# Four batches of attention and feed-forward: batches 0 and 1 attended together, feed-forwards 2 and 3 together, in place of a loop that overlaps one with the next

## The edit

The loop is gone and every pass is written out. The tiles of batches 0 and 1 are made in one scores phase that takes a pair of each in turn, with two sets of attention buffers, and their mix phases are interleaved by hand. Passes 2 and 3 are as before, but over feed-forwards 0 and 1, and those feed-forwards have two PSUM banks where they had four, so that a hidden product waits for the GELU of the product two before it. Feed-forwards 2 and 3 follow together, four banks each. The weights are not split any more: a DMA copies them to a staging buffer in memory and another brings them in as fp32r, and ScalarE adds up their low half-words for the branch. The gates come out of the latent query product, and reach all rows of a head through a small store and a load that repeats them. Several input arrays are joined into one, and the residual buffers are one per batch.

The diff, cut to its core:

```diff
+LANE = (0, 1, 0, 0)
+BEFORE = (None, None, 0, 2)
+REGION = (0, 0, 0, 1)
+FTURN = (0, 1, 2, 0)
+ORDER = ([(0, k) for k in range(NT)] + [(1, k) for k in range(NT)]
+         + [(b, k + i) for k in range(NT, NSC, 2) for b in (0, 1) for i in range(2)]
+         + [(2, k) for k in range(NSC)] + [(3, k) for k in range(NSC)])
+BOTH = range(2 * NT, 2 * NSC)
+RING = (3, 0, 1, 2)
...
-        sbank = [bank[i] for i in (0, 1, 6, 7)]
-        fbank = bank[4:8]
-        last_bank = [bank[i] for i in (0, 1, 2, 3)]
-        last_pair = [(bank[4], bank[5]), (bank[6], bank[7]), (bank[0], bank[1]), (bank[2], bank[3])]
+        misc = [(bank[6], bank[7]), (bank[4], bank[5]), (bank[6], bank[7]), (bank[6], bank[7])]
+        rem_bank = [bank[0], bank[3], bank[0], bank[0]]
+        fb = [(bank[4], bank[5])] * 2 + [bank[4:8], bank[0:4]]
+        def sbank(t):
+            return bank[RING[t % 4]]
...
+            pool.dma_start(wstage, wff).then_inc(stage_in, 16)
...
+            pool.wait_ge(stage_in, 16)
+            pool.dma_start(w[:, :].bitcast(F32).rearrange("p (i c) -> p i c", i=NCHECK), wstage.rearrange("(i p) c -> p i c", p=P)).then_inc(ff_in, 16)
...
+                low_halves = w[:, NPART * i:NPART * (i + 1)].bitcast(mybir.dt.uint16)[:, 0::2]
+                nc.scalar.activation(lowjunk, low_halves, ACT.Copy, accum_out=lowsum[:, i:i + 1]).then_inc(low_sum, 1)
...
+                for i, t in enumerate(("tl", "tr")):
+                    rows = NGATE * b + i * (D // HD)
+                    half = gstage[rows:rows + D // HD, :]
+                    sp.dma_start(of(b, t)[:, :], half.unsqueeze(1).to_broadcast([D // HD, HD, S])).then_inc(gates_in, 16)
...
+            for t in BOTH:
+                row_max(t)
+                if t >= BOTH[3]:
+                    transpose(t - 3)
+                if t == BOTH[-3]:
+                    remote_norm(0)
+            for t in BOTH[-3:]:
+                transpose(t)
+            largest_of_partitions()
+            gate_remote(0)
+            set_flag()
+            remote_norm(1)
+            combine(0)
+            pool_tokens(2)
+            gate_remote(1)
+            residual(0)
+            combine(1)
+            normalise(0, 0, x1_ready)
+            spread_latents(2)
+            residual(1)
+            split_x1(0)
...
+                    pe.wait_ge(hl_ready[n][r], turn(f, KC))
+                banks = fb[f]
+                if len(banks) == 2:
+                    if j < 2 and n == 1:
+                        pe.wait_ge(g1_ready[r], turn(f, j + 2) + 1)
+                    if j >= 2:
+                        pe.wait_ge((g1_ready, g2_ready)[n][r], turn(f, j - 2) + 1)
+                elif n == 1:
+                    pe.wait_ge(g1_ready[r], turn(f, j) + 1)
+                product(banks[j % len(banks)], 2 + KC * n, [(hh(f, n)[:, m, :], hl(f, n)[:, m, :]) for m in range(KC)], P * j, low,
+                        (h1_full, h2_full)[n][r])
...
-            scores_phase(0, False, False)
-            pe.wait_ge(r_in, 16 * NR_IN)
-            mix_phase(0, True, False, False)
+            shift(7)
+            for t in BOTH:
+                i = t - BOTH[0]
+                if i % 2 == 0:
+                    scores_of_two(t)
+                if i >= 2:
+                    shift(t - 2)
+                if 2 <= i < 6:
+                    transpose_latent(0, i - 2)
+                if i == 7:
+                    latent_values(0)
+                if 8 <= i < 12:
+                    transpose_latent(1, i - 8)
+            pe.wait_ge(r_in, 16 * 5)
+            shift(BOTH[-2])
+            latent_values(1)
+            shift(BOTH[-1])
+            pe.wait_ge(low_max, 1)
+            pe.wait_ge(rem_rec, 1)
+            nc.tensor.transpose(bank[7][0:1, 0:P], lowmost[:, :], c("ident")).then_inc(low_turned, 1)
+            remote(0)
+            queries(2)
+            pe.wait_ge(low_max, 2)
+            local_den(0)
+            local_num(0)
+            keys(2)
+            remote(1)
+            local_den(1)
+            local_num(1)
+            latents(2)
+            latent_queries(2)
+            out_projection(0)
+            values(2)
+            transpose_x1(0)
+            out_projection(1)
+            latent_scores(at(2, 0))
...
-                with pe.Fori(1, B - 1) as b:
-                    scores_phase(b, True, low)
-                    mix_phase(b, True, True, low)
-                scores_phase(B - 1, True, low)
-                mix_phase(B - 1, False, True, low)
+                scores_phase(2, 0, low)
+                mix_phase(2, True, 0, low)
+                scores_phase(3, 1, low)
+                mix_phase(3, False, 1, low)
 
                 for j in range(KC):
-                    first_layer(B - 1, j, last_pair[j][0], last_pair[j][1], None, low)
-                hidden_last(0, fbank, low)
-                hidden_last(1, last_bank, low)
-                last_layer(B - 1, fbank[0])
+                    for f in (2, 3):
+                        half = 2 * (j % 2)
+                        if f == 3 and j < 2:
+                            pe.wait_ge(p_ready, len(ORDER))
+                            pe.wait_ge(rem_gated, 4)
+                        first_layer(f, j, fb[f][half], fb[f][half + 1], j - 2 if j >= 2 else None, low)
+                for n in range(2):
+                    for f in (2, 3):
+                        if n == 0:
+                            pe.wait_ge(h_ready[REGION[f]], turn(f, KC))
+                        for j in range(KC):
+                            hidden(f, n, j, low)
+                for f in (2, 3):
+                    last_layer(f)
```

More of the change, by code:

```diff
@@ L9 @@
+import math
 from contextlib import ExitStack
@@ L46 @@
 NCONST = _at
-NHELD = CONST["wmask"][0]
+NHELD = CONST["chunk"][0]
+WEIGHT = {}
+_at = 0
+for _name, _n in (("q", D), ("qT", D), ("k", D), ("gate", 2), ("gq", LD), ("gates", NGATE), ("gk", LD), ("gv", LD), ("v", D)):
+    WEIGHT[_name] = (_at, _at + _n)
+    _at += _n
+NWEIGHT = _at
 NLN = NT + 6
@@ new lines, in layer @@
+        ff_shapes = (("th", [P, S], F32), ("uu", [P, S], F32), ("h32a", [P, KC, S], F32), ("h32b", [P, KC, S], F32), ("hh0", [P, KC, S], F32R),
+                     ("hl0", [P, KC, S], F32R), ("hh1", [P, KC, S], F32R), ("hl1", [P, KC, S], F32R))
+        size = sum(4 * math.prod(shape[1:]) for _, shape, _ in att_shapes)
+        used = sum(4 * math.prod(shape[1:]) for _, shape, _ in ff_shapes)
+        with ExitStack() as held:
+            att = [{name: held.enter_context(nc.sbuf_tensor(f"{name}_{i}", shape, dt)) for name, shape, dt in att_shapes} for i in range(2)]
@@ new lines, in layer @@
+        ff = [None, None]
+        ff[1] = {name: sb(f"{name}_f1", shape, dt) for name, shape, dt in ff_shapes}
+        sb("between", [P, (size - used) // 4])
+        ff[0] = {name: sb(f"{name}_f0", shape, dt) for name, shape, dt in ff_shapes}
+        sb("beyond", [P, (size - used) // 4])
+        for i in range(2):
+            att[i]["q32"] = att[i]["plT"][:, 0, :]
+            att[i]["oT"] = att[i]["hs"][:, 0, :]
+            att[i]["vs"] = att[i]["remn"][:, :].rearrange("p (t e) -> p t e", t=NT)
@@ new lines, in layer @@
+        xT_in, x_in = [sem(f"xT_in{b}") for b in range(B)], [sem(f"x_in{b}") for b in range(B)]
+        gates_ready, scales_ready, prep_pool, routs_zero, plat_zero, vbd_zero, lane_zero = (sem(n) for n in (
+            "gates_ready", "scales_ready", "prep_pool", "routs_zero", "plat_zero", "vbd_zero", "lane_zero"))
+        low_sum, low_max, low_turned, low_flag = (sem(n) for n in ("low_sum", "low_max", "low_turned", "low_flag"))
+        full = {n: sem(n + "_full") for n in ("q", "k", "gq", "gk", "gv", "v", "wg", "rt", "rnum", "rden", "rem", "num", "den", "out", "xt")}
@@ L162, in c, with wt, turn @@
             return cst[first:rows, a:e]
-        def first(b):
-            return isinstance(b, int) and b == 0
+        def wt(name, upto=None):
+            a, e = WEIGHT[name][0], WEIGHT[upto or name][1]
+            return ws[:, a:e]
         def lats(k):
             return LPT * (k + 1)
-        NW_IN, NM_IN, NR_IN, NF_IN = 6, 3, 5, 7
+        def turn(f, j=0):
+            return KC * FTURN[f] + j
+        NF_IN = 3
         block = ctx.enter_context(nc.Block())
@@ L212, in _ @@
+            residuals(0)
+            residuals(1)
+            replicate_gates(0)
+            tokens(2)
+            replicate_gates(1)
+            residuals(2)
+            sp.wait_ge(low_sum, NCHECK)
+            residuals(3)
+            replicate_gates(2)
+            tokens(3)
+            store(0)
+            replicate_gates(3)
+            store(1)
+            store(2)
+            store(3)
+            sp.wait_ge(out_st, 16 * B)
         @block.gpsimd
@@ L301, in _, with exp @@
+            for t in range(4 * NG):
+                add_halves(t)
+            inv_std(0, 0)
+            inv_std(1, 0)
+            scores_phase(2, 0)
+            mix_phase(2, 0)
+            scores_phase(3, 1)
+            mix_phase(3, 1)
```

(197 more changed lines are left out.)

900 lines of the change are left out of this document (383 added, 517 removed).

## The computation

```python
Q, K, V = x @ wq, x @ wk, x @ wv                      # 16 heads of 8
local = local_window_attn(Q, K, V)                    # windows of 32, keys of this window and the one before
GQ = x @ wgq                                          # 8 latent heads of 8
GK, GV = pool_to_latents(x @ wgk), pool_to_latents(x @ wgv)   # 64 latents, means of 8 tokens
rem = softmax(mask(GQ @ GK.T / sqrt(8))) @ GV @ r_out_w
gl, gr = sigmoid(Q . gate_local), sigmoid(Q . gate_remote)    # one of each per token and head
x = layernorm(x + (gl * local + gr * rem) @ w_out)
h = silu((x @ w1.T) * s1) * ((x @ w2.T) * s2)         # 128 -> 512
h = gelu((h @ h1.T) * sh1)                            # 512 -> 512
h = gelu((h @ h2.T) * sh2)                            # 512 -> 512
x = layernorm(x + (h @ w3.T) * s3)                    # 512 -> 128
```

## The kernel as it stood

| what | value |
|---|---|
| time, median of 3 runs | 293.1 us (289.9 to 293.91) |
| time of the profiled execution | 292.98 us |
| its span, first to last instruction | 291.1 us |
| mean granted TensorE clock | 0.894 |
| TensorE matmul busy | 227.4 us (78%) |
| VectorE busy | 168.6 us (58%) |
| ScalarE busy | 132.3 us (45%) |
| GpSimd busy | 93.7 us (32%) |

### Its profile

One profiled execution on the slowest core, in us unless ns is written; L12 is line 12 of the kernel. 1 busy time (PEld: TensorE's weight loads), 2 busy tenths in 40 slices (PEclk: granted clock), 3 DMA queues, 4 the chain that ended last, 5 costly groups with the idle time before them and its releaser, 6 DMA issues.

```text
span 291.1 us, 7947 instructions
## 1 busy us (share of the span) xinstructions
PE 227.4 (78%) x3418; PEld 155.2 (53%) x3433; DVE 168.6 (58%) x307; ACT 132.3 (45%) x252; POOL 93.7 (32%) x109
## 2 busy tenths in 40 slices
PE   2973766574658889999769889999878879869870
PEld 0342541152346645677647644777664467757660
DVE  1531537997403788763434798553768894275404
ACT  2223766017304764478124671685376451162530
POOL 5535863002001254350132470720534553003101
PEclk9996866599755899999966999999999999988997
DMA  5592000002000000010020000010010000000101
GB/s 151 145 365 63 2 2 1 2 2 73 2 5 2 2 6 0 2 36 2 6 74 5 2 2 2 0 38 0 5 39 2 2 2 0 0 2 0 36 0 36
DMA packets 7412, 8.14 MB, mean 28 GB/s; under 512 B 1072, under 2 KB 5760, under 8 KB 7376
## 3 DMA queue, kind: packets, MB, share of 16 engines
q1 hardware_dynamic: 6528, 4.64, 5.5%
q0 software_dynamic: 848, 2.96, 3.0%
HBM read 6.54 MB, written 1.05 MB: 26 GB/s over the span
## 4 chain that ended last, share of the span: by engine, by line
PE 52%; DVE 19%; ACT 9%; issue 9%; DMA 4%; POOL 2%; SPq 2%; POOLq 0%; ACTq 0%; DVEq 0%
PE bank L709 14%; PE bank L690 9%; PE bank L751 5%; PE bank L741 5%; DVE rrec L541 5%; PE bank L699 3%; DMA s3b<-s 3%; PE bank L674 3%; PE bank L767 2%; PE bank L684 2%; DVE rrec L555 2%; ACT ploc L313 2%; DMA gka<-const 2%; ACT th L347 2%; ACT wraw L385 2%
## 5 line engine op out<-in xcount | busy, mean ns | idle before, releaser
L255 POOL TENSOR_TENSOR hl<-wraw,hh 128x512 fp32r<-128x512 f32 x24 | 31.6, 1325 | 80.1 <-ACT hh L351 80.1
L503 DVE TENSOR_REDUCE nmax<-bank 128x8 fp32r<-128x512 f32 (+3 forms) x48 | 29.5, 621 | 43.3 <-PE bank L690 35.7
L709 PE MATMUL bank<-hh,whi 128*128 128x512 f32 x96 | 40.6, 423 | 2.1 <-POOL hl L255 2.1
L709 PE MATMUL bank<-hl,whi 128*128 128x512 f32 x96 | 37.7, 393 | 0.0
L385 ACT ACTIVATE wraw<-bank,scol 128x512 f32<-128x512 f32 x32 | 21.2, 686 | 25.2 <-PE bank L709 17.3
L239 POOL TENSOR_TENSOR veps<-var,eps 128x4 f32<-128x4 f32 x8 | 2.1, 268 | 89.7 <-DVE var L491 89.7
L690 PEld LDWEIGHTS bank<-k,qx 32*32 32x32 f32 x2048 | 23.9, 116 | 12.0 <-issue 12.0
L313 ACT ACTIVATE ploc<-bank 128x512 f32<-128x512 f32 x32 | 19.1, 598 | 23.6 <-PE bank L699 21.6
L690 PE MATMUL bank<-k,qx 32*32 32x64 f32 x2048 | 27.3, 252 | 2.6 <-issue 2.6
L351 ACT ACTIVATE hh<-wraw 128x512 fp32r<-128x512 f32 x32 | 19.9, 630 | 11.5 <-DVE wraw L520 6.2
L262 POOL TENSOR_TENSOR hs<-pT 128x256 f32<-128x256 f32 x32 | 22.8, 736 | 7.1 <-DVE pT L510 7.1
(11 more groups left out here) (120 smaller groups left out, 419.4 us busy)
## 6 DMA issues: line engine op xcount, KB each, us to landing
xTs<-xT SPq DMA_DIRECT2D x4, 256.0 KB, 3.1
xs<-x SPq DMA_DIRECT2D x4, 256.0 KB, 2.9
wraw<-h1T POOLq DMA_DIRECT2D x1, 1024.0 KB, 6.2
wraw<-h2T POOLq DMA_DIRECT2D x1, 1024.0 KB, 8.6
out<-yo SPq DMA_DIRECT2D x4, 256.0 KB, 2.6
pT<-const SPq DMA_DIRECT2D x1, 512.0 KB, 3.9
cst<-const SPq DMA_DIRECT2D x1, 302.0 KB, 3.0
wraw<-w1T POOLq DMA_DIRECT2D x1, 256.0 KB, 8.4
```

Of the source, the lines that this page charges most:

```text
L255: nc.gpsimd.tensor_tensor(hl[n][:, j, :], h32[n][:, j, :], hh[n][:, j, :].bitcast(F32), ALU.subtract).then_inc(hl_ready[n], 1)
L503: nc.vector.tensor_reduce(nmax[:, k, :], ps[:, 0:UB * n].rearrange("p (u n) -> p u n", n=n), AX.X, ALU.max, negate=True).then_inc(max_read ...
L709: last = nc.tensor.matmul(ps[:, :], wt, xt, start=(m == 0), stop=(m == len(terms) - 1))
```

## Measured

Slower: a run takes 5.7% more time than it did.

The changed kernel takes 308.97 us (median of 4 runs, 308.56 to 309.93) against 293.02 us for the kernel before on the same chip (4 runs): a ratio of 1.057, 95% interval 1.049 to 1.065. The profiled execution took 309.22 us, its span is 307.4 us and the mean granted clock 0.865. The forecast was 271 us. Medians and ranges are over all runs of a kernel; the ratios leave out runs of the slower state that the chip shows for any kernel.

A forecast was written before the change was run, and what follows sets the result against it. TensorE was taken to bound the scores and VectorE the mixing, with one pass of some 60 us dropped. Stages of 26, 39, 36, 58, 48 and 62 us made 269 us of span, plus about 2: 271 us, range 260 to 282.

The forecast's parts named there:

- The idea behind the sum: Whole kernel: drops one full stage of some 60 us, paid for by doubling the content of both thin ends; 269 us span.
- Start, 26 us forecast: Opening loads and projections: 19.4 us before, a second batch adds about 7, so 26 us.
- its sentence on how it could fail: Slower case, 0.02: score tiles stay loop-bound, weight staging holds up loads, VectorE's chains don't interleave; adds 20, 5, 8; 304 us.
- Scores, 39 us forecast: Score tiles of batches 0 and 1: TensorE's 19.0 us for one; two without weight-split waits about 39, to 65.
- Mixing, 36 us forecast: Mixing of batches 0 and 1: VectorE bounds it at about 36 us, one remote reciprocal hidden, weight checks gone; to 101.
- The two passes, 58 and 48 us forecast: Attention 2 over feed-forward 0: 60.2 less gate products and evacuations, 58; attention 3 over feed-forward 1: 49.8 less a little, 48.
- the "little": Pass of batch 3 over feed-forward 1: the 49.8 us of before, less a little, gives 48 us.
- The end, 62 us forecast: Feed-forwards 2 and 3 together after the last pass: about 62 us.
- the forecast's four terms: Last two feed-forwards: TensorE 24.4 us twice, about 3 filling the pipe, 3 for VectorE's first-layer products, tail about 8.

## Afterwards

### Why the prediction was wrong

The forecast was 271 us, a gain of 22 us; the kernel took 309.0 us, 16 us more than before. Its stages were the right ones, and every one of them came out longer than its term. In sum 38 us of span were missed: start 10, scores 8, mixing 8, the pass of batch 2 4, the pass of batch 3 4, the last two feed-forwards 4.

**The main cause: the order moves work, and saves none.** The idea behind the sum was that a full pass of some 60 us goes and that its attention and its feed-forward slip into the idle time of two thin stages. The removed pass was among the best filled parts of the kernel, with TensorE busy 55.8 of 61.8 us, so the step that failed is to book it as 60 us gone. With the rest of the change kept and the copy of the weights issued behind the opening loads, the old order (batch 0 alone, batches 1 to 3 each over a feed-forward, feed-forward 3 alone) takes 292.2 us (0.997 of the kernel before) and the new order 301.7 us (1.040): the order alone costs about 4%, and 11.5 us between the two traces. (The old order has its check of the weights two tiles later there; with the check where it was, ScalarE stood 9.4 us waiting for the late weights and the kernel took 295.3 us, 1.019, which still leaves 2% to the order.) The other part of the loss is the early copy of the weights, see the next paragraph. In the two traces the pass of 62.1 us came back as 8.8 us in the start, 29.0 us in scores and mixing and 28.0 us in the feed-forwards, 65.8 us together, of which TensorE works 50.1 us. The reading of the waits is that a second attention beside an attention waits for the same engine at the same places, above all for VectorE's norm: TensorE waits 3.7 us for it in the kernel before, where batch 0 is alone, 8.1 and 5.2 us with two batches side by side, and not at all in the passes with a feed-forward, which has other work for TensorE there. TensorE's idle time by the two spans went up, from 63.7 us before to 77.8 us, where the forecast needed it to fall to about 40 (269 less 229).

**Start, 26 us forecast, 36.0 measured.** The projections of the second batch were a little low (7 us forecast, 8.8 us more between the two traces with the late copy). Missed was the weight copy from memory to memory, which the change puts ahead of the opening loads: the constants took 12.3 us to land for 3.0, and TensorE stood 11.8 us. With that copy issued behind the opening loads the kernel took 301.7 us instead of 309.0, and the stage 28.2 us. The forecast put this at nothing, and at 5 us only in its sentence on how it could fail. The Trainium skill, "DMA: Bandwidth & Descriptors", section "Queues, rings and completion order", says that each transfer engine takes turns between the queues that have work for it, a packet at a time; by that rule a large copy from another queue slows small loads without being ahead of them in any queue, and the trace agrees, with 12.3 us against 4.1 us once the copy comes later.

**Scores, 39 us forecast, 47.4 measured.** TensorE's work was forecast as 39 us, twice its busy time for one batch and a little, and is 39.7 us. The step that failed is to take busy time for the length of the stage: with 16 tiles side by side TensorE is still not busy for 7.7 us (10.4 us with 8 tiles before, the waits for the weight split among them), 3.5 us of it behind exponentials. The clock is no better than before (0.71 in both), so the work isn't faster either.

**Mixing, 36 us forecast, 44.4 measured.** That VectorE's chain sets this stage was right: with the four reciprocals of batches 0 and 1 made copies the kernel took 302.6 us and the stage 38.4 us. Its work is 30.9 us, less than the 36 us of the forecast; the stage holds 13.5 us beside it, 8.5 us in which VectorE waits for products of TensorE, and the branch at the end. A chain that crosses engines at each step was added up from one engine's durations alone.

**The two passes, 58 and 48 us forecast, 61.9 and 51.7 measured.** The forecast took the length of each pass from its own row of before. But the pass of batch 2 now follows the emptiest stage, and its window from 126 to 142 us has a granted clock of 0.50. In the old order with the same details, the pass of batch 2 follows a full one and takes 55.95 us at a clock of 1.00; in the new order with the late copy 63.43 us at 0.86. In both orders the first pass behind the thin stages takes 62 to 63 us, so that leaving one pass out saves a later one, of 56 to 60 us by the traces of the old order, where the forecast in effect booked the 62 us of the first. The pass of batch 3 took 51.7 us at a clock of 0.97 and 49.8 and 49.4 us at 1.00 in the two kernels with the late copy, so the "little" that it should lose is not there. Extra matmuls in the idle time ahead of the pass of batch 2 raised the clock there from 0.64 to 0.91 and left the 0.50 of 126 to 142 us in the run that was traced; an idle stretch stayed between (TensorE busy 2.6 of 8 us), so what sets the clock here is open.

**The end, 62 us forecast, 66.1 measured.** TensorE's 48.5 us are the forecast's 2 x 24.4. Its idle time is 17.6 us where 14 were allowed (the forecast's four terms make 62.8, which it rounded to 62): VectorE makes eight first-layer products and half of the low parts and is busy 16.2 of the 18 us from 242 to 260 us, while TensorE is busy 9.4 us and waits, the last time for 7.4 us.

What was right: the work of TensorE in the scores and in the last stage, and VectorE as the engine of the mixing. The sentence on how it could fail named three of the costs, at 20 us for the scores, 5 for the start and 8 for the mixing, and came to 304 us; they measured 8, 10 and 8 us, and the two passes and the end, which it left out, 12 more. It had too high a price for the scores: a pair of tiles took 5.9 us and not 7.35. That way got 0.02; the chance of 0.94 for faster rested on lengths that were made of busy times.

### What to carry to other kernels

When a pipeline of two unlike stages has thin ends, two of the same kind put side by side can fill the holes badly, as here, where TensorE waited 13.2 us for two norms and 3.7 us for one; compare what each thin stage gains per added unit (here 29 and 28 us and 9 at the start) with what the overlapped pass costs per unit (62 us, or 56 to 60 behind another full pass), from traces, before it is rewritten. Don't add up one engine's busy time for a stage whose chain crosses engines: take its length before, and count its hand-offs again for each unit added. And a bulk copy that nobody waits for soon belongs behind the small loads that everybody waits for, even on another queue.

### What the runs showed of the hardware

- A copy of 2.6 MB from memory to memory on GpSimd's queue made a 182 KB load on SyncE's queue take 12.3 us to land; with the copy issued later, 4.1 us.
- The granted clock stood at 0.50 from 40 to 60 us with TensorE busy 18.75 of the 20 us, behind 8 us in which it was busy about 6 at 1.00; extra matmuls that filled the hole at the start in part left that as it was. From 126 to 142 us it was 0.50 with TensorE busy 12.64 of the 16 us. The Trainium skill, "TensorE: Matmul & The Clock Gate", Part 1, says that the clock is throttled by default and released by activity; here the rows behind the two stretches have 0.84 (60 to 83 us) and 1.00 (142 to 190 us), and what held it at 0.50 in them with TensorE that busy no run settles.
- A reciprocal of 128x512 on VectorE took 3.3 us, a copy in its place 0.67 us.
